# Top-1 mixture of experts: tokens sorted by expert, results scattered back to their tokens

### What does this kernel compute?

```python
def _L2_ffn_ref(x, gate_W, gate_b, W1, b1, W2, b2):    # E = 8 experts, D = 128, DFF = 512
    logits = jnp.einsum('btd,de->bte', x, gate_W) + gate_b
    top1 = jnp.argmax(logits, axis=-1).reshape(-1)
    flat_x = x.reshape(b * t, d)
    out = jnp.zeros_like(flat_x)
    for e in range(num_experts):
        mask = (top1 == e).astype(x.dtype)[:, None]
        h = jax.nn.gelu(flat_x * mask @ W1[e] + b1[e], approximate=False)
        out = out + (h @ W2[e] + b2[e]) * mask
    return out.reshape(b, t, d)
...
x = x + _L2_ffn_ref(_layernorm(x, axis=-1), L2_ffn_gate_W, L2_ffn_gate_b, L2_ffn_W1, L2_ffn_b1, L2_ffn_W2, L2_ffn_b2)
```

### Which lines change?

The loop over rounds and experts is replaced by straight code. All 32 blocks are normalised and the experts of all tokens chosen at once. Each token gets a place such that the tokens of one expert lie together and every expert begins at a multiple of 128 rows. GpSimd scatters the rows with 32 indirect DMAs, each row with its token's number in a 129th column, to a DRAM tensor that was first filled with unused rows (numbers past the 4096 tokens). 40 tiles of 128 rows are then loaded four at a time; a tile belongs to one expert, whose number TensorE reads into a register to address the weights. VectorE copies PSUM out, ScalarE applies Gelu. GpSimd scatters each tile's result by the token numbers to a second DRAM tensor, with an indirect DMA of its own per tile, and at most five groups of four tiles are held. At the end the results are read back in four parts and added to the residual.

```diff
+TILE_GROUP = 4
+TILES = B + E
+TILE_GROUPS = TILES // TILE_GROUP
+QUARTERS = 4
+QB = B // QUARTERS
+SCAN = 16
+HELD = 5
...
+        sorted_x = nc.dram_tensor("p6_sorted_x", [TILES * 128, D + 1], F32)
+        returned = nc.dram_tensor("p6_returned", [B * S + TILES * 128, D], F32)
+        rows_of = lambda g: sorted_x[g * TILE_GROUP * 128:(g + 1) * TILE_GROUP * 128, :].rearrange("(t p) d -> p t d", p=128)
+        number_column = lambda t: t[:, :, D:D + 1].bitcast(I32).rearrange("p t o -> p (t o)")
...
+            @block.sync
+            def _(sp):
+                sp.wait_ge(blank, 6)
+                for g in range(TILE_GROUPS):
+                    sp.dma_start(rows_of(g), unused[:, g * TILE_GROUP:(g + 1) * TILE_GROUP, :]).then_inc(cleared, 16)
+                sp.dma_start(b2[0:1, :, :], a["L2_ffn_b2"].rearrange("(o e) d -> o e d", o=1)).then_inc(b2_loaded, 16)
+                sp.wait_ge(scattered, 16 * B)
+                for g in range(TILE_GROUPS):
+                    if g >= HELD:
+                        sp.wait_ge(returns[g % HELD], 16 * TILE_GROUP * (g // HELD))
+                    sp.dma_start(xg[g % HELD][:, :, :], rows_of(g)).then_inc(xg_ready[g % HELD], 16)
+                for j in range(HELD):
+                    sp.wait_ge(returns[j], 16 * TILE_GROUP * (TILE_GROUPS // HELD))
+                for q in range(QUARTERS):
+                    sp.dma_start(yg[:, QB * q:QB * (q + 1), :],
+                                 returned[0:B * S, :].rearrange("(p b) d -> p b d", b=B)[:, QB * q:QB * (q + 1), :]).then_inc(gathered[q], 16)
+
+            @block.gpsimd
+            def _(pool):
+                nc.gpsimd.memset(b2[:, :, :], 0.0).then_inc(blank, 1)
+                nc.gpsimd.memset(tri[:, :], 1.0).then_inc(tri_ready, 1)
+                nc.gpsimd.memset(unused[:, :, 0:D], 0.0).then_inc(blank, 1)
+                pool.iota(row_ids[:, :], pattern=[[128, TILES]], base=B * S, channel_multiplier=1).then_inc(blank, 1)
+                pool.iota(token_ids[:, :], pattern=[[1, B]], base=0, channel_multiplier=B).then_inc(blank, 1)
+                pool.wait_ge(blank, 4)
+                nc.gpsimd.tensor_copy(number_column(unused), row_ids[:, :]).then_inc(blank, 1)
+                nc.gpsimd.tensor_copy(number_column(xn), token_ids[:, :]).then_inc(blank, 1)
+                pool.wait_ge(tri_ready, 1)
+                pool.affine_select(out=tri[:, :], in_=tri[:, :], compare_op=ALU.is_gt, fill=0.0, base=0, pattern=[[1, 128]],
+                                   channel_multiplier=-1).then_inc(tri_ready, 1)
+                for q in range(QUARTERS):
+                    own_rows = slice(QB * q, QB * (q + 1))
+                    pool.wait_ge(moments, q + 1)
+                    nc.gpsimd.tensor_tensor(ve[:, own_rows], mv[:, own_rows, 1], k["eps"][:, 0:QB], ALU.add).then_inc(eps, 1)
+                    pool.wait_ge(eps, q + 1)
+                    nc.gpsimd.tensor_tensor(rs[:, own_rows], ve[:, own_rows], k["minus_half"][:, 0:QB], ALU.pow).then_inc(rstd, 1)
+                pool.wait_ge(cleared, 16 * TILE_GROUPS)
+                pool.wait_ge(xn_ready, QUARTERS)
+                pool.wait_ge(pos_ready, 1)
+                for b in range(B):
+                    nc.gpsimd.indirect_dma_start(sorted_x[:, :], bass.IndirectOffsetOnAxis(ap=pos[:, b:b + 1], axis=0), xn[:, b, :], None
+                                                 ).then_inc(scattered, 16)
+                for t in range(TILES):
+                    g, j = t // TILE_GROUP, t % TILE_GROUP
+                    pool.wait_ge(y_ready, t + 1)
+                    pool.wait_ge(xg_ready[g % HELD], 16 * (g // HELD + 1))
+                    nc.gpsimd.indirect_dma_start(returned[:, :], bass.IndirectOffsetOnAxis(ap=xg[g % HELD][:, j, D:D + 1].bitcast(U32), axis=0),
+                                                 yb[g % HELD][:, j, :], None).then_inc(returns[g % HELD], 16)
+
            @block.vector
            def _(dve):
...
+                def statistics(q):
+                    for b in range(QB * q, QB * (q + 1)):
+                        nc.vector.bn_stats(stat[:, b, :], k["x"][:, b, :]).then_inc(stats, 1)
+                    dve.wait_ge(stats, QB * (q + 1))
+                    for b in range(QB * q, QB * (q + 1)):
+                        last = nc.vector.bn_aggr(mv[:, b, :], stat[:, b, :])
+                    last.then_inc(moments, 1)
+
+                def normalise(q):
+                    dve.wait_ge(rstd, q + 1)
+                    for b in range(QB * q, QB * (q + 1)):
+                        last = nc.vector.tensor_scalar(xn[:, b, 0:D], k["x"][:, b, :], mv[:, b, 0:1], rs[:, b:b + 1], ALU.subtract, ALU.mult)
+                    last.then_inc(xn_ready, 1)
+
+                for buf in prefix:
+                    nc.vector.memset(buf[:, 0:SCAN, :], 0.0)
+                for q in range(QUARTERS):
+                    statistics(q)
+                    if q:
+                        normalise(q - 1)
+                normalise(QUARTERS - 1)
+
+                dve.wait_ge(lg_ps, B // GB)
+                nc.vector.tensor_tensor(lg[:, :, :], ps[:, 2, 0:B * E].rearrange("p (b e) -> p b e", e=E), bc(k["r_gateb"][:, :], 1, B),
+                                        ALU.add).then_inc(route, 1)
+                dve.wait_ge(route, 1)
+                nc.vector.tensor_reduce(top[:, :], lg[:, :, :], AX.X, ALU.max).then_inc(route, 1)
+                dve.wait_ge(route, 2)
+                nc.vector.tensor_tensor(hit[:, :, :], lg[:, :, :], bc(top[:, :], 2, E), ALU.is_equal).then_inc(route, 1)
+                dve.wait_ge(route, 3)
+                nc.vector.tensor_tensor(prior[:, :, :, :], bc(hit[:, :, :], 2, E), bc(k["lower"][:, :, :], 1, B), ALU.mult).then_inc(route, 1)
+                dve.wait_ge(route, 4)
+                nc.vector.tensor_reduce(before[:, :, :], prior[:, :, :, :], AX.X, ALU.add).then_inc(route, 1)
+                dve.wait_ge(route, 5)
+                nc.vector.scalar_tensor_tensor(out=sel[:, :, :], in0=before[:, :, :], scalar=0.5, in1=hit[:, :, :], op0=ALU.is_lt,
+                                               op1=ALU.mult).then_inc(sel_ready, 1)
+
+                dve.wait_ge(rank_ps, 1)
+                nc.vector.tensor_copy(prefix[0][:, SCAN:, :].rearrange("p b e -> p (b e)"), ps[:, 1, 0:B * E]).then_inc(route, 1)
+                for j in range(5):
+                    old, new, step = prefix[j % 2], prefix[(j + 1) % 2], 1 << j
+                    dve.wait_ge(route, 6 + j)
+                    nc.vector.tensor_tensor(new[:, SCAN:, :], old[:, SCAN:, :], old[:, SCAN - step:SCAN - step + B, :], ALU.add
+                                            ).then_inc(route, 1)
+                summed = prefix[1]
+                dve.wait_ge(route, 11)
+                nc.vector.tensor_scalar(share[:, :], summed[:, SCAN + B - 1, :], 1.0 / 128, 63.5 / 128, ALU.mult, ALU.add).then_inc(route, 1)
+                dve.wait_ge(rank_ps, 2)
+                nc.vector.tensor_tensor(place[:, :, :], ps[:, 0, 0:B * E].rearrange("p (b e) -> p b e", e=E),
+                                        summed[:, SCAN - 1:SCAN - 1 + B, :], ALU.add).then_inc(route, 1)
...
+                dve.wait_ge(route, 18)
+                dve.wait_ge(sel_ready, 1)
+                nc.vector.tensor_tensor(own[:, :, :], moved[:, :, :], sel[:, :, :], ALU.mult).then_inc(route, 1)
+                dve.wait_ge(route, 20)
+                nc.vector.tensor_reduce(posf[:, :], own[:, :, :], AX.X, ALU.add).then_inc(route, 1)
+                dve.wait_ge(route, 21)
+                nc.vector.tensor_copy(pos[:, :], posf[:, :]).then_inc(pos_ready, 1)
+
...
+                def rows_copy(t):
+                    dve.wait_ge(xT_ps, t + 1)
+                    if t >= 2:
+                        dve.wait_ge(h_ps, t - 1)
+                    nc.vector.tensor_copy(xT[t % 2][:, :], ps[:, 6 + t % 2, 0:128]).then_inc(xT_ready, 1)
+
+                def hidden_copy(t):
+                    dve.wait_ge(h_ps, t + 1)
+                    if t >= 2:
+                        dve.wait_ge(hT_ps, t - 1)
+                    nc.vector.tensor_copy(h[t % 2][:, :], ps[:, 2 + t % 2, :]).then_inc(h_ready, 1)
+
+                def output_copy(t):
+                    g = t // TILE_GROUP
+                    dve.wait_ge(y_ps, t + 1)
+                    if g >= HELD:
+                        dve.wait_ge(returns[g % HELD], 16 * TILE_GROUP * (g // HELD))
+                    nc.vector.tensor_copy(yb[g % HELD][:, t % TILE_GROUP, :], ps[:, t % 2, 0:D]).then_inc(y_ready, 1)
+
+                for s in range(TILES + 3):
+                    if s < TILES:
+                        rows_copy(s)
+                    if 1 <= s <= TILES:
+                        hidden_copy(s - 1)
+                    if s >= 3:
+                        output_copy(s - 3)
+                for q in range(QUARTERS):
+                    xb = k["x"][:, QB * q:QB * (q + 1), :]
+                    dve.wait_ge(gathered[q], 16)
```

(194 more changed lines are left out.)

### What does the profiler show before the change?

The page is one execution under the profiler, slowest core; times in us unless marked ns, Lnnn a source line. Parts: engine busy times, 40 slices in busy tenths (PEclk is TensorE's granted clock), DMA queues, the critical chain, the costliest instruction groups (busy, mean ns, idle before and its releaser), DMA issues. The chain is left out here.

```text
span 6389.2 us, 168512 instructions
## 1 busy us (share of the span) xinstructions
PE 5301.4 (83%) x63263; PEld 3348.6 (52%) x63263; DVE 4762.1 (75%) x9259; ACT 4076.2 (64%) x11684; POOL 2639.5 (41%) x1918
## 2 busy tenths in 40 slices
PE   3665999899899988998999899889188999688885
PEld 1232555555555555555555555557166666455553
DVE  4766899699879977996899699867875222888864
ACT  3765888488758866885788488835044333677752
POOL 4765444344434433443444344410000000899970
PEclk9776999999999999999999999989599999899987
DMA  1000444244424433442444244400000000000000
GB/s 46 2 3 18 116 118 114 73 117 116 111 77 118 115 87 100 117 118 77 109 116 116 70 117 118 115 9 0 27 1 0 0 0 0 1 0 0 0 0 13
DMA packets 291092, 392.37 MB, mean 61 GB/s; under 512 B 93806, under 2 KB 112452, under 8 KB 290628
## 3 DMA queue, kind: packets, MB, share of 16 engines
q1 hardware_dynamic: 290884, 389.66, 23.1%
HBM read 28.79 MB, written 2.10 MB: 5 GB/s over the span
## 5 line engine op out<-in xcount | busy, mean ns | idle before, releaser
L1240 POOL TENSOR_TENSOR p_sq<-p_qn,p_tabB 128x512 f32<-128x512 f32 x768 | 1360.0, 1790 | 1695.2 <-DVE p_qn L938 1695.2
L1145 ACT ACTIVATE ps<-ps,p_nm 128x64 f32<-128x64 f32 x3072 | 894.3, 298 | 238.8 <-DVE p_nm L956 238.1
L725 PE MATMUL ps<-p_wqkv,p_zT 128*128 128x512 f32 x1536 | 765.4, 621 | 166.8 <-DVE k_z L974 164.0
L1145 ACT ACTIVATION_READ_ACCUMULATOR ps<-ps,p_nm 128x1 f32 x3072 | 665.1, 217 | 0.0
L916 DVE TENSOR_REDUCE p_ss<-p_sq 128x16 f32<-128x1024 f32 x384 | 467.5, 1217 | 58.4 <-ACT p_sq L1123 34.9
L951 DVE TENSOR_TENSOR p_rope<-p_rope,p_sq 128x1024 f32<-128x1024 f32 x384 | 471.4, 1228 | 36.8 <-POOL p_sq L1240 9.7
L725 PEld LDWEIGHTS ps<-p_wqkv,p_zT 128*128 128x128 f32 x1536 | 264.9, 192 | 432.5 <-issue 426.9
L938 DVE TENSOR_TENSOR p_qn<-ps,p_rn 128x1024 f32<-128x1024 f32 x384 | 468.2, 1219 | 25.1 <-issue 24.4
L1119 ACT COPY p_vx<-ps 128x512 f32<-128x512 f32 x768 | 462.5, 602 | 29.0 <-PE ps L731 24.5
L944 DVE TENSOR_TENSOR p_rope<-p_qn,p_tabA 128x1024 f32<-128x1024 f32 x384 | 470.4, 1225 | 13.1
L739 PE MATMUL ps<-k_ident,p_rope 128*128 128x128 f32 x3072 | 420.9, 281 | 66.9 <-DVE p_rope L951 42.3
(11 more groups left out here) (397 smaller groups left out, 11597.1 us busy)
## 6 DMA issues: line engine op xcount, KB each, us to landing
p_vwin<-p_vx SPq DMA_DIRECT2D x2304, 128.0 KB
p_vwin<-p_vx SPq DMA_DIRECT2D x768, 64.0 KB
p_wqkv<-in_L_ffn_Wqkv_dram SPq DMA_DIRECT2D x18, 512.0 KB
p_fz<-k_z SPq DMA_DIRECT2D x48, 127.0 KB
p_wo<-in_L_ffn_Wo_dram SPq DMA_DIRECT2D x6, 512.0 KB
k_moe_w<-in_L_ffn_W_dram SPq DMA_DIRECT2D x1, 2048.0 KB
out_dram<-k_x SPq DMA_DIRECT2D x1, 2048.0 KB
p_w<-in_L_ffn_W_dram SPq DMA_DIRECT2D x6, 341.0 KB
```

Of the source, the lines that this page charges most:

```text
L725: last = nc.tensor.matmul(ps[:, 2 * l + j, :], zT[p][:, :], wqkv[:, j, h, :], start=True, stop=True)
L1145: last = nc.scalar.activation(own, own, ACT.Exp, bias=nm[l][:, one], accum_out=den[l][:, one])
L1240: last = nc.gpsimd.tensor_tensor(out[:, :, :, half * H2:(half + 1) * H2], qn[l][:, :, :, (1 - half) * H2:(2 - half) * H2], bc(tabB[:, :, h ...
```

### What were the times without the change?

| | |
|---|---|
| median of the timed runs | 6385.16 us |
| profiled execution, its own time | 6390.94 us |
| its span, first to last instruction | 6389.2 us |
| busy: PE (matmul) / PEld (weight load) | 5301.4 us (83%) / 3348.6 us (52%) |
| busy: DVE / ACT / POOL | 4762.1 (75%) / 4076.2 (64%) / 2639.5 us (41%) |
| in the stretch 4889 to 5429 us: PE / DVE / ACT / POOL | 499.20 / 116.98 / 192.82 / 9.34 us of 540 |
| mean granted TensorE clock of the span | 0.927 of full speed |

### What was expected?

The prediction took TensorE to bound the old 534 us mixture. New terms 40, 48 and 3, 146 and 17 us gave 254, about 264 with clock and fetching, saving 270: 6115 us, range 6060 to 6185.

### Faster or slower?

Change in run time: -4.9%.

The changed kernel takes 6073.43 us, the median of 4 runs (6069.32 to 6080.59), against 6384.17 us (6381.30 to 6391.81) of the kernel before beside it. The ratio is 0.9513, 95% interval 0.9496 to 0.9529: 310.7 us less, about 301 to 322. The profiled execution spans 6078.8 us.

A forecast was written before the change was run, and what follows sets the result against it.

The forecast's parts named there:

- The side and the mechanism: Whole kernel: 0.96 chance faster by over 0.2%, since TensorE-bound top-1 mixture computes 40 one-expert tiles instead of eight experts per token.
- the tile loop: Expert tiles in the mixture: 2.7 us of TensorE work each, about 3.4 with register loads and handoffs, 43 steps, 146 us.
- the tail: End of the mixture: a last scatter, 2 MB read back and the last add, 17 us.
- Norm, logits and routing: Start of the mixture, once for all 32 row blocks: 24 us to normalise plus 16 for routing, together 40 us.
- The stores that fill the first DRAM tensor with unused rows: Clearing stores at the start of the mixture, expected to land under the 40 us of norm, logits and routing.
- 32 row scatters: GpSimd's scatters of the rows before the tiles, nothing beside them: 1.5 us each, 48 us, and 3 for the first load.
- register loads and handoffs: In the tile loop: they make each tile's 2.7 us of TensorE work about 3.4 us.
- the 40 result scatters: GpSimd's scatters beside the tile loop: stay below TensorE's time unless one costs over 3.4 us.
- An allowance of 10 us: Added to the mixture's 254 us for a lower clock after TensorE's idle time and more instruction fetching: about 264.
- what follows as only moving forward: Everything after the mixture: claimed only to move forward, with the mixture saving 270 us of 534.
- The strongest way to slower: All 72 scatters serial on GpSimd at 7 us each: stage 561 us, ending at 6412 us; slower overall had chance 0.03.
- the 3.4 that the prediction named: Tile loop: us per result scatter above which GpSimd's 40 scatters would no longer stay below TensorE's step.

### Why was the prediction right?

It foretold 6115 us in a range of 6060 to 6185, and 6073.43 was measured. The side and the mechanism held. One term of the sum, the tile loop, was put 39 us too high; the other misses were smaller. That the total still lay in the range was partly luck, as told below.

The main cause of the outcome is the removed TensorE work. Before, every token went through eight experts, 463.3 us of expert matmuls in a stage of 535.1 us; now 40 tiles, each of one expert, need 85.6 us of them and the stage takes 211.4. The kernel before with only one expert of eight left in its loop had a mixture of 135.8 us and took 5976.18 us, 400.5 less: the expert passes alone are worth more than the whole gain. Sorting, scatters, the tail and partly filled tiles take back about 76 us, by the difference of the two stages.

The steps of the sum, against the changed kernel's trace:

- Norm, logits and routing were put at 40 us and took 45.3. TensorE's granted clock is 0.50 throughout, and VectorE waits 10.2 us for the last logits, a wait that the sum left out. The stores that fill the first DRAM tensor with unused rows lay under it, as foretold: the first scatter waited 26.7 us for the places of the tokens and came right behind them.
- 32 row scatters were put at 1.5 us each, a value between two GpSimd operations of the profile, 48 us and 3 for the first load. They took 1.32 each on average, 43.3 us until the first load was issued, and the first tile was turned 2.9 us later.
- The tile loop is the step that missed. It was put at 3.4 us a step over 43 steps, 146 us: 2.7 of TensorE work and 0.7 for "register loads and handoffs". It took 107.2 us, 2.52 a tile, which is below the 2.8 to 4.5 us that the range was said to allow. The 0.7 us make 30 of the missing 39 us. With the expert numbers fixed when the kernel is written, so that nothing is read into registers, the mixture took 210.8 us against 211.4: the reads cost 0.6 us in all, not 0.7 us a step. Handoffs cost next to nothing either: TensorE was busy for 105.14 of the 107.2 us and waited 1.4 for other engines, and with the first matmul of each tile done twice a tile took 3.35 us, the whole matmul more. The other 9 us are the price of the matmuls themselves. The prices came from a stage granted 0.94 of the full clock: 0.88 us for the first matmul. Doubling it here added 3.35 - 2.52 = 0.83, which is 0.94 of 0.88.
- That the 40 result scatters lie beside the loop and cost it nothing was right. With all of them held back until the last tile the loop took 107.1 instead of 107.2 us and the mixture 49.2 us more.
- The tail was put at 17 us and took 11.3, last scatter, read-back and adds together.
- An allowance of 10 us for a lower clock and for instruction fetching was added on top. In the loop TensorE was granted 0.97 of the full clock, and 1.00 from 5000 us on, against 0.94 in the stage before, so the allowance had the wrong sign there. In the first part the clock was low, 0.50, and its whole time is counted above. No run priced the fetching of instructions.

Together: 5.3 - 4.7 - 0.1 - 38.8 - 5.7 - 10 = -54.0 us, which is 264 against the 210.0 from the first statistics to the last add. Of these 54 the total shows only 42. The prediction took what follows as only moving forward, and in the two profiled executions what lies outside the mixture was 13 us longer. With the same source code there, six profiles had 5837.5 to 5867.4 us outside the mixture, and the changed kernel's was the longest. The luck is here: had the rest lasted as in the kernel before, the total would have been 6073.4 - 13.3 = 6060.1 us, at the very edge of the range of 6060 to 6185.

The strongest way to slower, all 72 scatters at 7 us each, was far off: 1.26 us from one to the next in a dense series. The price at which GpSimd would pace the loop is by this trace 2.52 us a scatter, not the 3.4 that the prediction named, because the loop was faster; no run tried it.

### What carries over to other kernels?

Price a stage engine by engine, TensorE at the clock that it will be granted there, and don't add handoffs to every step of a pipeline that has depth: in this loop that runs three steps ahead, with its operands double buffered, the bound engine's own time was the whole time (105.14 us of 107.2). A scatter by GpSimd took about 1.26 us of GpSimd's time here, for 128 rows of half a kilobyte; beside a loop step of 2.5 us it was free, and in the open, as with the 32 that place the rows, each one counted. Sorting for sparsity pays when the dense work removed is more than what the sorting adds: here about 400 us removed for some 76 spent.

### What did the runs show of the hardware?

One scatter and one VectorE product that ran at the same time were both slow. In the changed kernel's timeline from 4942 to 4950 us (columns: start, duration, engine, line, operation):

```profile
4947.09 2.33 DVE L2357 TENSOR_TENSOR p_terms<-p_is_own,k_T_b 128x1280 f32<-128x1280 f32 x1
4947.75 2.53 POOL L2267 DMA_INDIRECT p_sorted_x<-p_xn,p_pos  x1 [0.30 <-issue]
4949.46 1.49 DVE L2360 TENSOR_REDUCE p_bias<-p_terms 128x160 f32<-128x1280 f32 x1
```

The second scatter took 2.53 us where the median is 0.958, and VectorE's 1,280-element product 2.33 us where its reduction of the same 1,280 elements took 1.49 and a 2,048-element product 2.29. In the three other kernels with this code the same pair took 2.53 to 2.56 and 2.33 to 2.37 us. Both inputs of the product lie in SBUF, and the scatter takes its row numbers from there; no run parted the two. The Trainium skill, page "SBUF — State Buffer", section "Who interferes with whom", says that a VectorE instruction with two SBUF inputs contends with a GpSimd instruction that reads SBUF; the two rows agree with it. In the tile loop, where VectorE copies out of PSUM, all 40 scatters took 957 to 959 ns.

TensorE's granted clock in the first 45 us of the stage stayed at 0.50 of full speed, the lower of its two levels of 1.2 and 2.4 GHz, also in the stretch below, in which it was busy for 14.74 of 15 us (columns as above):

```profile
4915.00:4930.00 15.00, 14.74 (x73) 14.75 (x73) 6.56 (x33) 3.52 (x6) 2.15 (x3) 0.50 0.56 77
```

TensorE was turning blocks and computing logits of 8 columns each, and in the 14.1 us before had been busy for 3.67. The tile loop follows on 46.2 us without any matmul. Its first turn is at 4992.4 us; over the 10 us around that the mean clock was 0.56, and from 5000 us on 1.00:

```profile
4990.00:5000.00 10.00, 7.28 (x18) 3.71 (x18) 2.75 (x7) 1.65 (x3) 0.00 (x0) 0.56 0.51 132
5000.00:5010.00 10.00, 9.07 (x63) 7.24 (x63) 3.86 (x10) 5.01 (x19) 2.88 (x3) 1.00 0.07 22
```

The data of a result scatter land 2.2 us after issue (median of 40), and a group of four tiles is loaded in 3.1 us (median of 10). The Trainium skill, page "DMA: Bandwidth & Descriptors", section "Anatomy of one DMA — SWDGE (gpsimd) path", states a fixed cost of about 2 us for a DMA that GpSimd issues; the 2.2 us agree with it.
